# Two waits of TensorE between the first three projections of an attention layer

## The chip, the cores and the metric

The kernel runs on the eight cores of one Trainium2 chip, in two dies of four cores. Each core does the whole network for eight of the 64 sequences and nothing is exchanged between cores. The metric is device time in microseconds (us) of the slowest core.

## The reference

The network is patch embedding, gated delta-rule attention, a mixture of experts, a state-space layer and a last dense layer, each with a residual. All is in float32. The change touches the front of the attention: three projections, each followed by a causal convolution of four taps and a SiLU.

```python
def _causal_dwconv(x, w, b):          # K = 4 taps, depthwise
    ...
    return silu(y)
q = _causal_dwconv(x @ Wq, qcw, qcb)  # x: (64, 32, 256), Wq: (256, 1024)
k = _causal_dwconv(x @ Wk, kcw, kcb)
v = _causal_dwconv(x @ Wv, vcw, vcb)
q, k = _rope(q, cos, sin), _rope(k, cos, sin)
...
o = _delta_rule(q, k, v, alpha, beta, D_param)
```

## The kernel before

A core holds its 256 tokens (8 sequences of 32) as columns, with features on the 128 partitions. The 1024 inner features of the attention are cut in HC = 8 chunks of 128 features, two heads each. Every engine has its own program, written out by hand, and the programs meet at semaphores. For chunk n:

- TensorE `project(n)` (L382) multiplies the normalised tokens by the key, query and value weights: six matmuls of 256 columns, which the trace shows as twelve records. The result lies in one of two pairs of PSUM banks, so `project(n)` with n of 2 or more first waits until chunk n-2 has been copied (`raw_copied` at 3(n-1)).
- ScalarE `raw(n)` copies the three projections into a padded buffer (L535) and then makes, for each of the three kinds, the value of the last tap with its bias (L538). Each of these three counts `raw_copied` up by one. For this the projection must be complete.
- VectorE `tap(n, j)` (L655) adds taps j = 0, 1, 2, each a row of three operations, one a kind. Each operation counts `conv_step` up by one, nine for a chunk. Row 0 needs `raw_copied`, the later rows need the row before.
- ScalarE `silu(n)` (L548) waits for the nine taps, then `square_q(n)` (L554).
- TensorE `exchange(n)` (L392) turns neighbouring features for the rotary embedding; VectorE `rotate(n)` multiplies by cosine (L663) and by sine (L667, which needs the exchange), `add_rotated(n)` adds (L674).
- TensorE `compare(n)` (L402, L410, L418) makes lengths and scores, and ScalarE `keep(n)` stores them.

TensorE issues project(0), project(1), and then for n = 0 to 8 project(n+2), exchange(n), compare(n-1), as far as they exist. ScalarE runs raw(0), raw(1), loads the SiLU table (L583), and then for each n silu(n), keep(n-2), raw(n+2), square_q(n). VectorE runs for each n tap(n, 0), add_rotated(n-2), tap(n, 1), tap(n, 2), rotate(n-1). After the last chunk come the gate projections (L372) on TensorE and a long triangular solve on VectorE, then the output projection, the experts (L1000 and L1017 are their matmuls), the state-space layer and the last layer. SyncE issues the weight loads of the later stages in order, without waiting for the chunks.

Of the kernel before, what the change touches and what calls it, by code (L numbers as in the profile page):

```python
# [230 lines left out]
def phase_attention(nc, mem, ps, dram, loads, moe):  # L231
# [44 lines left out]
    with ExitStack() as ctx:  # L276
# [32 lines left out]
        def proj_banks(n):  # L309
            return ps[:, 2 * (n % 2):2 * (n % 2) + 2, :].rearrange("p b w -> p (b w)")  # L310
# [46 lines left out]
        def _(pe):  # L357
            def gate_inputs():
                for s in range(SUBS):
                    for k in range(KD):  # L360
                        mm = pe.matmul(ps[:, SMALL_BANK, s * 2 * HEADS:(s + 1) * 2 * HEADS],
                                       xn[:, k, s * P:(s + 1) * P], mem.w_ab[:, k, :],
                                       start=(k == 0), stop=(k == KD - 1))
                mm.then_inc(ab_summed, 1)
# [12 lines left out]
            def project(n):  # L377
                if n >= 2:
                    pe.wait_ge(raw_copied, 3 * (n - 1))
                for kind in range(3):  # L380
                    for k in range(KD):
                        mm = pe.matmul(proj_banks(n)[:, kind * N:(kind + 1) * N],  # L382
                                       mem.w_kqv[:, kind, k, n * P:(n + 1) * P], xn[:, k, :],
                                       start=(k == 0), stop=(k == KD - 1))
                mm.then_inc(projected, 1)

            def exchange(n):

                pe.wait_ge(acted_ready, n + 1)
                if n:  # L390
                    pe.wait_ge(rotated, 2 * n)
                pe.matmul(ps[:, TURN_BANK, :], cst["turn"], acted[n % 2][:, 0:2].rearrange("p a b -> p (a b)"),  # L392
                          start=True, stop=True).then_inc(shuffled, 1)

            def compare(n):

                pe.wait_ge(q_squared, n + 1)
                if n == 0:
                    pe.wait_ge(ab_kept, 1)
                for s in range(SUBS):  # L400
                    at = LENGTHS + s * HEADS + 2 * n
                    mm = pe.matmul(ps[:, SMALL_BANK, at:at + 2], q_square[:, s * P:(s + 1) * P], cst["pick2"],  # L402
                                   start=True, stop=True)
                mm.then_inc(lengths_summed, 1)

                if n:
                    pe.wait_ge(score_kept, n)
                    pe.wait_ge(v_kept, n)
                for s in range(SUBS):
                    mm = pe.transpose(ps[:, V_BANK, V_AT + s * P:V_AT + (s + 1) * P], acted[n % 2][:, 2, s * P:(s + 1) * P],  # L410
                                      cst["ident"])
                mm.then_inc(v_turned, 1)
                pe.wait_ge(kq_ready, n + 1)
                for q in range(SEQ):
                    sub, j = divmod(q, SPB)
                    for e in range(2):
                        h = slice(e * DH, e * DH + DH)
                        mm = pe.matmul(ps[j * L:j * L + L, E_BANK + e, sub * 2 * L:(sub + 1) * 2 * L],  # L418
                                       kq[n % 2][h, 0, q * L:(q + 1) * L], kq[n % 2][h, :, q * L:(q + 1) * L],
                                       start=True, stop=True)  # L420
                mm.then_inc(scored, 1)
# [8 lines left out]
            pe.wait_ge(norm.is_normed, 1)  # L430
            gate_inputs()
            project(0)
            project(1)
            for n in range(HC + 1):
                if n + 2 < HC:
                    project(n + 2)
                if n < HC:
                    exchange(n)
                if n:
                    compare(n - 1)  # L440
# [1692 lines left out]
```

## Time and profile before

| what | value |
|---|---|
| median of 3 runs | 295.27 us (295.08 to 295.35) |
| the profiled execution's own time | 294.13 us |
| its span, slowest core (core 2) | 292.0 us |
| spans of the eight cores | 287.7 to 292.0 us |
| TensorE busy | 263.9 us (90%) |
| VectorE busy | 190.2 us (65%) |
| ScalarE busy | 156.2 us (53%) |
| mean granted TensorE clock, core 2 | 0.875 |

The span runs from the first to the last instruction of a core. The granted clock is TensorE's, as a share of full speed: 1.00 is 2.4 GHz, 0.50 is 1.2 GHz. In the rows PE is TensorE's matmuls, PEld its weight loads, DVE is VectorE, ACT is ScalarE, POOL is GpSimd; scratch is the large on-chip buffer and ps_layers the PSUM banks.

### The profile page before, as it was taken

Reading aid. Unit: us, or ns where it says so; the run is one execution under the profiler, and the core shown is the slowest. Engines: PE = TensorE matmul, PEld = TensorE weight load, DVE = VectorE, ACT = ScalarE, POOL = GpSimd, SP = SyncE. Lnnn points to the kernel's source line nnn. Section 1 sums busy time; section 2 is a strip of 40 time slices with the busy share of each in tenths; the row PEclk is TensorE's granted clock in tenths of the full one; section 3 lists DMA queues with packets and bytes.
Section 4 is the critical chain, followed back from the end, with each engine's and each line's share of the span. In section 5 each row is a group of like instructions: output and inputs, shape, how many; then the busy total and the mean of one; then the engine's idle time right before and its main releaser. Section 6 shows DMA issues by size and latency. Waiting matters only on the chain. (4 is left out here: it accounts for less than half of the span.)

```text
span 292.0 us, 5562 instructions; the slowest of 8 cores (287.7 to 292.0 us)
## 1 busy us (share of the span) xinstructions
PE 263.9 (90%) x2199; PEld 213.1 (73%) x2199; DVE 190.2 (65%) x393; ACT 156.2 (53%) x372; POOL 64.5 (22%) x69
## 2 busy tenths in 40 slices
PE   5989799986996789999999999999998979999593
PEld 3868577764783668989999999999998825665152
DVE  0023899999999947215315532475996969998842
ACT  1013986773529526244508111749963596887924
POOL 0010000000000000005503303042473615677610
PEclk9999888887588888888888888899999799999979
DMA  7999999300000000006920020000700003400000
GB/s 150 361 305 332 325 327 324 112 2 0 2 0 1 4 4 0 2 0 168 317 95 0 2 72 2 1 0 17 262 16 0 4 0 92 197 3 0 0 18 18
DMA packets 7035, 25.83 MB, mean 88 GB/s; under 512 B 905, under 2 KB 1745, under 8 KB 6114
## 3 DMA queue, kind: packets, MB, share of 16 engines
q1 hardware_dynamic: 7010, 25.49, 27.3%
q8 instruction: 17, 0.28, 0.4%
q14 instruction: 8, 0.07, 0.1%
HBM read 25.19 MB, written 0.30 MB: 87 GB/s over the span
## 5 line engine op out<-in xcount | busy, mean ns | idle before, releaser
L1413 ACT ACTIVATE scratch<-scratch 128x124 f32<-128x124 f32 x128 | 38.5, 386 | 4.7 <-DVE scratch L1512 2.6
L1512 DVE TENSOR_TENSOR_SCAN scratch<-scratch,ps_layers 128x512 f32<-128x512 f32 x32 | 37.9, 1207 | 2.0 <-ACT ps_layers L1398 1.2
L1245 PE MATMUL ps_layers<-scratch,const 128*128 128x512 f32 x64 | 31.3, 615 | 3.0 <-POOL scratch L1580 3.0
L655 DVE SCALAR_TENSOR_TENSOR scratch<-scratch,vec 128x256 f32<-128x256 f32 x72 | 29.8, 486 | 1.9 <-ACT scratch L538 1.9
L1127 POOL TENSOR_TENSOR scratch<-scratch 128x512 f32<-128x512 f32 x16 | 19.9, 1270 | 47.0 <-DVE scratch L1099 27.5
L382 PE MATMUL ps_layers<-scratch 128*128 128x256 f32 x96 | 25.4, 425 | 0.0
L1550 POOL MEMSET scratch<- 128x48 f32 x1 | 0.1, 148 | 110.7 <-POOLq L276 110.7
L1245 PEld LDWEIGHTS ps_layers<-scratch,const 128*128 128x128 f32 x64 | 11.5, 194 | 17.1 <-issue 9.3
L1580 POOL TENSOR_TENSOR scratch<-scratch,w_up_early 128x512 f32<-128x512 f32 x16 | 17.3, 1090 | 28.2 <-DVE scratch L1512 17.2
L382 PEld LDWEIGHTS ps_layers<-scratch 128*128 128x128 f32 x96 | 19.8, 211 | 4.1 <-issue 0.6
L1099 DVE SCALAR_TENSOR_TENSOR scratch<-scratch,ps_layers 128x512 f32<-128x512 f32 x16 | 10.2, 680 | 14.0 <-ACT scratch L1050 14.0
L1000 PE MATMUL ps_layers<-scratch,w_up_early 128*128 128x128 f32 x128 | 18.3, 301 | 0.0
L1580 POOL TENSOR_TENSOR scratch<-scratch,w_down_early 128x512 f32<-128x512 f32 x15 | 16.4, 1096 | 8.2 <-DVE scratch L1512 8.2
L1017 PE MATMUL ps_layers<-scratch,w_down_early 128*128 128x128 f32 x128 | 17.8, 299 | 0.0
L1108 DVE TENSOR_TENSOR scratch<-scratch,ps_layers 128x512 f32<-128x512 f32 x16 | 10.9, 680 | 10.3 <-PE ps_layers L1000 4.3
L1000 PEld LDWEIGHTS ps_layers<-scratch,w_up_early 128*128 128x128 f32 x128 | 17.2, 216 | 0.3 <-issue 0.2
L1017 PE MATMUL ps_layers<-scratch 128*128 128x128 f32 x128 | 17.1, 293 | 0.3 <-DVE scratch L1108 0.3
L1000 PE MATMUL ps_layers<-scratch 128*128 128x128 f32 x128 | 17.3, 293 | 0.0
L1017 PEld LDWEIGHTS ps_layers<-scratch,w_down_early 128*128 128x128 f32 x128 | 16.7, 211 | 0.4
L1017 PEld LDWEIGHTS ps_layers<-scratch 128*128 128x128 f32 x128 | 16.3, 208 | 0.6 <-DVE scratch L1108 0.5
L1000 PEld LDWEIGHTS ps_layers<-scratch 128*128 128x128 f32 x128 | 16.3, 208 | 0.3
L392 PE MATMUL ps_layers<-scratch,const 128*128 128x512 f32 x16 | 10.1, 719 | 5.3 <-DVE scratch L667 2.7
(225 smaller groups left out, 517.2 us busy)
## 6 DMA issues: line engine op xcount, KB each, us to landing
scratch<-in_Wkqv SPq DMA_DIRECT2D x1, 3072.0 KB, 17.7
scratch<-in_x_and_W SPq DMA_DIRECT2D x4, 512.0 KB, 8.5
w_up_early<-in_W_up SPq DMA_DIRECT2D x4, 512.0 KB, 19.4
w_down_early<-in_W_down SPq DMA_DIRECT2D x4, 512.0 KB, 20.6
scratch<-in_W_up SPq DMA_DIRECT2D x4, 512.0 KB, 9.8
scratch<-in_W_down SPq DMA_DIRECT2D x4, 512.0 KB, 11.0
scratch<-in_Wg SPq DMA_DIRECT2D x1, 1024.0 KB, 20.7
scratch<-in_Wo SPq DMA_DIRECT2D x1, 1024.0 KB, 23.7
```

The source lines that it names most:

```text
L382: mm = pe.matmul(proj_banks(n)[:, kind * N:(kind + 1) * N], mem.w_kqv[:, kind, k, n * P:(n + 1) * P], xn[:, k, :], start=(k == 0), stop=(k ...
L392: pe.matmul(ps[:, TURN_BANK, :], cst["turn"], acted[n % 2][:, 0:2].rearrange("p a b -> p (a b)"), start=True, stop=True).then_inc(shuffled, 1)
L655: dve.scalar_tensor_tensor(own, padded[n % 2][:, kind * SEQ:(kind + 1) * SEQ, j:j + L], tap_weight(kind, n, j), own, ALU.mult, ALU.add).th ...
L1000: mm = pe.matmul(self.ps[:, self.UP[e % 2], m * P:(m + 1) * P], w_up[:, k, m * P:(m + 1) * P], self.norm.xn[i][:, k, :], start=(k == 0), s ...
L1017: mm = pe.matmul(self.ps[:, self.DOWN, c * P:(c + 1) * P], w_down[:, m, c * P:(c + 1) * P], self.acts[e % 2][:, m, :], start=(e == 0 and m ...
L1099: dve.scalar_tensor_tensor(gated, gated, 1.0, self.ps[:, self.GATE[e % 2], :], ALU.add, ALU.mult).then_inc(self.gate_read, 1)
L1108: dve.tensor_tensor(self.acts[s % 2].rearrange("p a b -> p (a b)"), self.gated[s % GATED].rearrange("p a b -> p (a b)"), self.ps[:, self.U ...
L1127: pool.tensor_tensor(self.gated[s % GATED], self.gated[s % GATED], self.shares_sb[i][:, e:e + 1].broadcast_to([P, FC, P]), ALU.mult).then_ ...
L1245: pe.matmul(self.ps[:, self.SUMS, :], self.mem.cst["ident"], self.weighed[(i * STATES + n) % Y_BUFFERS].rearrange("p a b -> p (a b)"), sta ...
L1413: a = act.activation(out[:, c, :, 1:L], self.delta[i].rearrange("p c (q l) -> p c q l", l=L)[:, c, :, 1:L], ACT.Exp, scale=self.neg_a[:, w ...
L1512: dve.tensor_tensor_scan(state, self.factor[s % FACTORS].rearrange("p a b -> p (a b)"), self.input_bank(s), 0.0, ALU.mult, ALU.add).then_i ...
L1580: return engine.tensor_tensor(self.weighed[s % Y_BUFFERS], self.state[s % STATE_BUFFERS], self.rows[i][:, n // 2, 1, n % 2:n % 2 + 1, :].b ...
```

## The change

TensorE gets two more waits. It starts project(1) only when ScalarE has made its first conv value of chunk 0 (`raw_copied` at 1), and project(2) only when VectorE has done the first row of taps of chunk 0 (`conv_step` at 3). Nothing else is changed; no instruction is added on another engine.

```diff
--- before.py
+++ after.py
@@ -430,8 +430,11 @@
             pe.wait_ge(norm.is_normed, 1)
             gate_inputs()
             project(0)
+            pe.wait_ge(raw_copied, 1)
             project(1)
             for n in range(HC + 1):
+                if n == 0:
+                    pe.wait_ge(conv_step, 3)
                 if n + 2 < HC:
                     project(n + 2)
                 if n < HC:
```

## Rows read from the trace of the kernel before

**Rows 1.** The page: its first line, VectorE's share, granted clock in 40 slices.

```profile
span 292.0 us, 5562 instructions; the slowest of 8 cores (287.7 to 292.0 us)
...
PE 263.9 (90%) x2199; PEld 213.1 (73%) x2199; DVE 190.2 (65%) x393; ACT 156.2 (53%) x372; POOL 64.5 (22%) x69
...
PEclk9999888887588888888888888899999799999979
```

**Rows 2.** Order of time, core 2: start us, us, what, count [idle before, releaser].

```profile
25.85 8.35 PE L382 MATMUL ps_layers<-scratch 128*128 128x256 f32 x36
...
28.80 0.82 ACT L535 ACTIVATE scratch<-ps_layers 128x768 f32<-128x768 f32 x1 [0.31 <-PE ps_layers L382]
29.52 1.46 ACT L538 ACTIVATE scratch<-ps_layers,vec 128x256 f32<-128x256 f32 x3
30.10 7.34 DVE L655 SCALAR_TENSOR_TENSOR scratch<-scratch,vec 128x256 f32<-128x256 f32 x18 [1.88 <-ACT scratch L538]
31.33 0.83 ACT L535 ACTIVATE scratch<-ps_layers 128x768 f32<-128x768 f32 x1 [0.35 <-PE ps_layers L382]
...
33.53 1.28 ACT L583 ACT_TABLE_LOAD   x1
34.83 0.84 ACT L548 ACTIVATE scratch<-scratch 128x768 f32<-128x768 f32 x1
...
35.73 1.34 PE L392 MATMUL ps_layers<-scratch,const 128*128 128x512 f32 x2 [1.52 <-ACT scratch L548]
...
37.95 0.69 DVE L667 TENSOR_TENSOR scratch<-ps_layers,const 128x512 f32<-128x512 f32 x1
...
38.55 1.27 DVE L655 SCALAR_TENSOR_TENSOR scratch<-scratch,vec 128x256 f32<-128x256 f32 x3
```

**Rows 3.** Order of time, core 2, the end of the chunks.

```profile
62.34 1.22 PE L392 MATMUL ps_layers<-scratch,const 128*128 128x512 f32 x2
...
64.77 0.70 DVE L667 TENSOR_TENSOR scratch<-ps_layers,const 128x512 f32<-128x512 f32 x1
...
69.66 0.84 ACT L548 ACTIVATE scratch<-scratch 128x768 f32<-128x768 f32 x1 [1.57 <-DVE scratch L655]
```

**Rows 4.** Stretches, core 2: us; busy of PE, PEld, DVE, ACT, POOL; PEclk; DMA; GB/s.

```profile
30.00:32.00 2.00, 2.00 (x10) 1.65 (x10) 1.90 (x5) 1.65 (x4) 0.00 (x0) 1.00 1.04 334
32.00:34.00 2.00, 2.00 (x9) 1.50 (x7) 2.00 (x6) 1.98 (x5) 0.00 (x0) 0.85 1.02 350
...
36.00:62.00 26.00, 26.00 (x221) 19.41 (x221) 26.00 (x59) 18.87 (x42) 0.00 (x0) 0.81 0.66 221
140.00:165.00 25.00, 25.00 (x199) 24.42 (x198) 9.52 (x27) 11.23 (x18) 5.63 (x5) 0.81 0.30 105
165.00:190.00 25.00, 24.94 (x196) 24.08 (x194) 10.85 (x18) 8.25 (x16) 5.00 (x4) 0.81 0.08 23
195.00:220.00 25.00, 25.00 (x224) 24.09 (x224) 19.32 (x27) 20.52 (x60) 12.79 (x12) 1.00 0.26 86
```

**Rows 5.** Short stretches, core 2, TensorE alone: us; busy; PEclk; DMA; GB/s.

```profile
32.00:32.50 0.50, 0.50 (x4) 0.94 0.92 344
32.50:33.00 0.50, 0.50 (x4) 0.81 1.01 377
193.00:193.50 0.50, 0.50 (x6) 0.82 0.00 0
193.50:194.00 0.50, 0.50 (x6) 1.00 0.00 0
```

**Rows 6.** A short stretch, core 0, TensorE alone.

```profile
195.00:195.50 0.50, 0.50 (x7) 1.00 0.00 0
```

**Rows 7.** A stretch of core 0's first projections, TensorE alone.

```profile
25.50:28.50 3.00, 3.00 (x8) 0.50 1.07 386
```

**Rows 8.** Order of time, core 0: ScalarE's copy of chunk 0.

```profile
29.34 0.82 ACT L535 ACTIVATE scratch<-ps_layers 128x768 f32<-128x768 f32 x1 [1.99 <-PE ps_layers L382]
```

**Rows 9.** A stretch of core 5's project(3), TensorE alone.

```profile
35.50:38.50 3.00, 3.00 (x8) 0.50 0.99 264
```

**Rows 10.** Order of time, core 5: project(3), and the second and third row of chunk 2's taps.

```profile
34.92 4.63 PE L382 MATMUL ps_layers<-scratch 128*128 128x256 f32 x12
...
38.37 2.46 DVE L655 SCALAR_TENSOR_TENSOR scratch<-scratch,vec 128x256 f32<-128x256 f32 x6
```

## The prediction

> **What bounds the kernel now.** I read the page first [rows 1]. The span is 292.0 us on the slowest of eight cores; TensorE is busy through most of it, and the line of granted clocks stands near 8 in most of the slices before the last third and near 9 after it. Neither says what the changed stage waits for. So the second view is the order of time on core 2 from 25.5 us [rows 2]. TensorE starts its 36 projection records (chunks 0, 1, 2, twelve each) at 25.85. ScalarE copies chunk 0 from 28.80, its conv values start at 29.52, and VectorE's first tap starts at 30.10. From there 18 taps (two chunks) run in 7.34 us with no idle time between them, and the next row of VectorE follows directly. The rows one VectorE period on, and again at 62 to 70 us [rows 3], show the same thing: VectorE's rows carry no wait, while ScalarE's SiLU of the last chunk at 69.66 waited 1.57 us for the taps. The table by stretches confirms it: from 36 to 62 us VectorE is busy 26.00 of 26.00 us [rows 4]. TensorE is listed as busy all that time too, so it needs a second look: its exchange for chunk 5 starts at 62.34 and takes 1.22 us, and VectorE uses it only at 64.77 [rows 3], 1.2 us later. VectorE leads the stage, TensorE follows with little room.
>
> Last I read the granted clock in short stretches. On core 2 it is 1.00 (the 2.4 GHz level) until 32.4 us, then 0.81, between the two levels, and back at 1.00 from 193.5 us [rows 5]: 161 us at 0.81, with TensorE listed as busy at both edges. Core 0 reaches 1.00 again by 195.0 [rows 6].
>
> **The first wait** (raw_copied 1, ahead of project(1)). In the trace project(1) follows project(0) at once. A projection alone costs 28.80 − 25.85 = 2.95 us from its first record to the start of ScalarE's copy; back to back the next copy starts 31.33 − 28.80 = 2.53 us later, and 0.35 us of that was waiting [rows 2]. In the changed kernel project(1) starts when the first conv value exists, which is when the first tap can start: 30.10. Its copy then starts at 30.10 + 2.95 = 33.05 instead of 31.33, 1.7 us later. The last part of this projection falls past 32.4, where the clock is 0.81: 0.65 us of it takes 1/0.81, so at most 0.15 us more, to 33.2.
>
> VectorE's first tap comes 30.10 − 28.80 = 1.30 us after a copy starts [rows 2], so the first tap of chunk 1 can start at 34.35 to 34.5. Chunk 0's nine taps take half of 7.34 us and end at 30.10 + 3.67 = 33.77. VectorE so stands idle 0.58 to 0.73 us. Its second and third tap follow ScalarE's conv values, which come every 1.46/3 = 0.49 us against 0.41 us a tap (7.34/18): up to 0.16 us more, of which chunk 0 pays the same already. Nothing covers this, as VectorE has no idle time from here to the last chunk. I take **0.75 us** at VectorE, bounds 0.55 and 0.9.
>
> What is queued behind the wait: everything of TensorE. ScalarE's copy of chunk 1 is 1.7 us late, so its table load (33.53) and its SiLU of chunk 0 (34.83) are too; SiLU then starts at 36.6. The exchange, 35.73 − 34.83 = 0.90 us behind it, starts at 37.5 and ends by 38.8. VectorE wanted it at 37.95; with its own 0.75 us it wants it at 38.7. This is a second meeting point within 0.1 us of binding. Later ones have room: 1.2 us at chunk 5 [rows 3], of which the difference of the two delays (1.7 − 0.75) takes 0.95. No load is queued behind TensorE here, and SyncE's and GpSimd's queues get no new wait.
>
> **The second wait** (conv_step 3, ahead of project(2)). It is met when VectorE's first row of three taps is done, 30.10 + 3 × 0.41 = 31.3, or 31.4 with the last tap's own end. TensorE reaches the wait only after project(1), which it began at 30.10 and which takes 2.5 us: 32.6. I cost it at nothing. If project(1) were free of its own wait, the cover would be gone and this wait would hold TensorE for nothing worse than from 30.9 to 31.4. So there is one pause of about 1.5 us, from some 28.6 to 30.1, and a longer one of TensorE ahead of the exchange.
>
> **The price of the clock's lower level.** Core 0 ran 25.5 to 28.5 us at 0.50 (1.2 GHz) [rows 7], and ScalarE there waited 1.99 us for its first copy where core 2 waited 0.31 [rows 2, 8]: 1.7 us for a projection in front of which VectorE is empty. Core 5 ran 35.5 to 38.5 us at 0.50 [rows 9]; its project(3) took 4.63 us instead of some 3.3, yet the taps behind it show no wait [rows 10]. So a low level costs up to 1.7 us in project(1) and nothing in project(3).
>
> **What a shift is worth at the end.** After the last chunk VectorE's chain goes on without TensorE, so 0.75 us passes through to the expert stage. There TensorE sets the pace: from 140 to 190 us it is busy 49.94 of 50 us, with VectorE below half [rows 4]. If the return to 1.00 keeps its distance from the fall, and the fall its time, the shift ends a little smaller (0.75 × 0.81 = 0.6), if both move with the work it stays 0.75. I take 0.7 us. The profiled execution took 294.13 us, 2.1 us around its span; the shift makes it 294.8. The median of the runs is 295.27, 1.14 us above that execution, so the forecast on the median is 295.27 + 0.7 = **296.0 us**, its own range 295.6 to 296.8. A difference of 0.2%, 0.6 us, is about what a measurement of this kernel can tell from none.
>
> **Rivals.**
>
> *The fall of the clock does not come (faster).* The clock falls in core 2's third back-to-back projection, with VectorE and ScalarE at work and 334 to 350 GB/s of loads beside it [rows 4, 5]. A pause of all cores ahead of this could leave it at 1.00 through the expert stage. For it: from 195 to 220 us TensorE is busy 25.00 of 25 us at 1.00 and the clock stays there [rows 4]. Against it: taps, ScalarE, loads and project(1) and (2) then still coincide, from 30.1 to some 35.5 us, longer than the 2.3 us between the first tap and the fall in the trace. Price: at 0.81 it does 199 and 196 records in 25 us each, at 1.00 it does 224 [rows 4], so the same work takes 0.88 of the time; by the clocks alone 0.81. On the 82 us from about 111 to 193 that is 10 to 15.5 us less. With the 0.7 us: 280.5 to 286, middle 283.5. It decides wherever the fall stays away past the start of the expert stage.
>
> *The fall comes later and so does the return.* If the 161 us at 0.81 [rows 5] move along, each us that the fall is put off buys nothing while VectorE leads and costs 0.12 to 0.19 us behind 193.5. A fall 5 to 15 us later gives 0.6 to 2.9 us on top: 296.6 to 299.
>
> *A low level in project(1).* The pause could be followed by the 0.50 clock on one of the slowest cores. Against it: core 2's idle time of 1.52 us ahead of the exchange was not followed by it [rows 2, 4]. Price 1.7 us more: 297.7.
>
> *The pause is hidden.* 295.3. It needs idle time on VectorE between 33 and 70 us, of which the rows show none; only spans that end on another core, with room, speak for it (287.7 to 292.0 [rows 1]).
>
> The Trainium skill, TensorE: Matmul & The Clock Gate, Part 1, describes a peak-current limiter that takes a whole die to 13/16 of the clock once three of its cores run dense matmuls, and holds it while that load lasts. The level agrees with the trace's 0.81. By that rule a pause of 1.5 us changes nothing and the sum stays 296.0; its second half does not agree with the return to 1.00 at 193.5 us with TensorE busy, so I don't lean on it.
>
> **How the numbers follow.** Chances: forecast 0.50; fall stays away 0.24; fall later 0.10; low level 0.08; hidden 0.08. The predicted time is the likeliest case's, 296.0. Leaving out the fast case would leave out more than 2 in 10 together with the tails, so the range goes down to 281.0, into that case, and up to 298.6, most of the later fall. Faster by over 0.2%: the fast case and a little of the hidden one, 0.26. Within 0.2%: the hidden case and the lower part of the forecast, 0.16. Slower: 0.58.
>
> **What would show it.** In the profile after: TensorE idle some 1.5 us between projection records 12 and 13 and none between 24 and 25; ScalarE's second copy near 33.1; one idle time of VectorE of 0.6 to 0.75 us at the first tap of chunk 1 and none at the sine product; the SiLU of chunk 0 near 36.6. The clock line tells the rivals apart: 0.81 from some 32 to 195 us is the forecast, 1.00 between 110 and 190 the fast rival, a fall at 40 or later with a return behind 200 the second. The prediction is wrong if the clock is no longer at 0.81 in the expert stage, or if the exchange for chunk 0 makes VectorE wait as well.

## The result, and the profile after

The changed kernel took 286.24 us (median of five executions, 282.78 to 294.13), the kernel before 295.20 us (295.08 to 295.35). The ratio is 0.965, 95% interval 0.957 to 0.972: 3.5% faster, where 0.24% slower was forecast. Ratios with an interval, here and below, leave out executions in which one group of cores ran at a lower clock than the rest; medians and counts leave nothing out.

The page of the changed kernel, profiled at 282.78 us:

```profile
span 280.7 us, 5563 instructions; the slowest of 8 cores (278.1 to 280.7 us)
...
PE 246.8 (88%) x2199; PEld 195.9 (70%) x2199; DVE 190.4 (68%) x393; ACT 156.2 (56%) x372; POOL 64.6 (23%) x69
...
PEclk9998899998579599999999999999999999999988
```

Beside [rows 1], VectorE and ScalarE did the same work in the same time; TensorE's busy time is 17 us less, and the row of 8s in slices 12 to 26 is a row of 9s from slice 15 on. Stretches of core 2 (us; busy of PE, PEld, DVE, ACT, POOL; granted clock; DMA share; GB/s):

```profile
30.00:32.00 2.00, 2.00 (x11) 1.75 (x10) 2.00 (x5) 0.39 (x1) 0.00 (x0) 1.00 0.95 332
32.00:34.00 2.00, 2.00 (x11) 1.74 (x10) 1.54 (x5) 1.57 (x3) 0.00 (x0) 1.00 1.03 340
36.00:62.00 26.00, 24.34 (x230) 17.85 (x230) 26.00 (x59) 21.39 (x46) 0.00 (x0) 1.00 0.72 230
...
140.00:165.00 25.00, 25.00 (x235) 24.49 (x234) 13.84 (x31) 9.57 (x16) 7.54 (x6) 1.00 0.25 90
165.00:190.00 25.00, 24.67 (x231) 23.17 (x230) 13.32 (x30) 13.27 (x25) 7.47 (x6) 1.00 0.07 23
```

The clock is 1.00 (2.4 GHz) where [rows 4, 5] have 0.81, and in the expert stage TensorE does 235 and 231 records in 25 us instead of 199 and 196: the same work in 0.85 of the time. No core of this execution shows 0.81 for longer than half a microsecond. The changed place itself, core 2 in order of time (this core began its projections 0.6 us earlier than in [rows 2]; L538, L541, L551, L658, L670 are the former L535, L538, L548, L655, L667):

```profile
25.26 2.85 PE L382 MATMUL ps_layers<-scratch 128*128 128x256 f32 x12
...
28.20 0.82 ACT L538 ACTIVATE scratch<-ps_layers 128x768 f32<-128x768 f32 x1 [0.30 <-PE ps_layers L382]
...
29.51 3.77 DVE L658 SCALAR_TENSOR_TENSOR scratch<-scratch,vec 128x256 f32<-128x256 f32 x9 [1.87 <-ACT scratch L541]
...
29.53 5.47 PE L382 MATMUL ps_layers<-scratch 128*128 128x256 f32 x24 [1.43 <-ACT scratch L541]
32.43 0.83 ACT L538 ACTIVATE scratch<-ps_layers 128x768 f32<-128x768 f32 x1 [2.04 <-PE ps_layers L382]
...
33.75 3.77 DVE L658 SCALAR_TENSOR_TENSOR scratch<-scratch,vec 128x256 f32<-128x256 f32 x9 [0.46 <-ACT scratch L541]
...
35.94 0.84 ACT L551 ACTIVATE scratch<-scratch 128x768 f32<-128x768 f32 x1
...
38.04 0.68 DVE L670 TENSOR_TENSOR scratch<-ps_layers,const 128x512 f32<-128x512 f32 x1
```

TensorE pauses 1.43 us after 12 records and then runs 24 in one piece: the second wait never holds. VectorE stands idle 0.46 us at chunk 1, and the sine product of chunk 0 does not wait.

### The profile page after: what moved, and what is told of

The parts are those of the page before. It is cut to its first block and busy times, and to the rows that moved or that the text cites. A ratio compares the mean times of both kernels' runs of the same rounds, so it can differ in the third digit from the quotient of the medians.

```text
span 280.7 us, 5563 instructions; the slowest of 8 cores (278.1 to 280.7 us)
## 1 busy us (share of the span) xinstructions
PE 246.8 (88%) x2199; PEld 195.9 (70%) x2199; DVE 190.4 (68%) x393; ACT 156.2 (56%) x372; POOL 64.6 (23%) x69
## 5 line engine op out<-in xcount | busy, mean ns | idle before, releaser
L658 DVE SCALAR_TENSOR_TENSOR scratch<-scratch,vec 128x256 f32<-128x256 f32 x72 | 29.9, 477 | 4.0 <-ACT scratch L541 4.0
L382 PE MATMUL ps_layers<-scratch 128*128 128x256 f32 x96 | 24.2, 405 | 1.4 <-ACT scratch L541 1.4
L382 PEld LDWEIGHTS ps_layers<-scratch 128*128 128x128 f32 x96 | 18.6, 199 | 5.6 <-ACT scratch L541 2.1
L1003 PE MATMUL ps_layers<-scratch,w_up_early 128*128 128x128 f32 x128 | 16.1, 277 | 0.0
L1020 PE MATMUL ps_layers<-scratch,w_down_early 128*128 128x128 f32 x128 | 16.0, 278 | 0.0
L1003 PE MATMUL ps_layers<-scratch 128*128 128x128 f32 x128 | 15.8, 277 | 0.0
L1020 PE MATMUL ps_layers<-scratch 128*128 128x128 f32 x128 | 15.4, 276 | 0.0
L1003 PEld LDWEIGHTS ps_layers<-scratch,w_up_early 128*128 128x128 f32 x128 | 15.1, 192 | 0.3 <-issue 0.2
L1020 PEld LDWEIGHTS ps_layers<-scratch,w_down_early 128*128 128x128 f32 x128 | 14.9, 192 | 0.4
L1003 PEld LDWEIGHTS ps_layers<-scratch 128*128 128x128 f32 x128 | 14.9, 192 | 0.3
L1020 PEld LDWEIGHTS ps_layers<-scratch 128*128 128x128 f32 x128 | 14.8, 192 | 0.1
```

The costliest lines, as they stand in the source:

```text
L382: mm = pe.matmul(proj_banks(n)[:, kind * N:(kind + 1) * N], mem.w_kqv[:, kind, k, n * P:(n + 1) * P], xn[:, k, :], start=(k == 0), stop=(k ...
L658: dve.scalar_tensor_tensor(own, padded[n % 2][:, kind * SEQ:(kind + 1) * SEQ, j:j + L], tap_weight(kind, n, j), own, ALU.mult, ALU.add).th ...
L1003: mm = pe.matmul(self.ps[:, self.UP[e % 2], m * P:(m + 1) * P], w_up[:, k, m * P:(m + 1) * P], self.norm.xn[i][:, k, :], start=(k == 0), s ...
L1020: mm = pe.matmul(self.ps[:, self.DOWN, c * P:(c + 1) * P], w_down[:, m, c * P:(c + 1) * P], self.acts[e % 2][:, m, :], start=(e == 0 and m ...
```

## The experiments

The first question was whether the pause kept the clock up. Eighteen runs on five chips, each beside the kernel before on the same chip, gave more than that. I call these chips B to F, in the order of the series, and the chip of the result A; its number is not on record, so it may be one of the five. The clock falls and returns in pairs of cores (0 and 1, 2 and 3, 4 and 5, 6 and 7). A pair is counted as fallen where its mean clock over the execution is under 0.90; such pairs lie at 0.89 or less.

| chip | kernel | executions with a fallen pair | fallen pairs | median without one, us |
|---|---|---|---|---|
| A | before | 5 of 5 (by their times) | 4 of 4 in the profile | none |
| A | changed | 1 of 5 | 2 of 20 | 285.65 |
| B | before | 5 of 7 | 7 of 28 | 284.44 |
| B | first wait only | 4 of 4 | 5 of 16 | none |
| B | second wait only | 5 of 5 | 10 of 20 | none |
| B | pause filled, zeros | 4 of 4 | 6 of 16 | none |
| B | pause filled, data | 6 of 6 | 13 of 24 | none |
| C | before | 17 of 17 | 53 of 68 | none |
| C | changed | 4 of 6 | 8 of 24 | 286.34 |
| C | loads held back | 14 of 14 | 29 of 56 | none |
| C | long pause, only ahead of project(2) | 6 of 6 | 11 of 24 | none |
| C | both waits raised | 3 of 7 | 3 of 28 | 288.64 |
| D | before | 1 of 35 | 2 of 140 | 284.89 |
| D | changed | 0 of 13 | 0 of 52 | 286.15 |
| D | pause filled, zeros | 0 of 12 | 0 of 48 | 285.18 |
| D | pause filled, data | 0 of 12 | 0 of 48 | 286.19 |
| D | longer second pause | 0 of 12 | 0 of 48 | 285.31 |
| E | before | 1 of 35 | 2 of 140 | 285.31 |
| E | changed | 0 of 12 | 0 of 48 | 286.00 |
| E | pause filled, zeros | 0 of 12 | 0 of 48 | 286.41 |
| E | pause filled, data | 0 of 12 | 0 of 48 | 285.96 |
| E | both waits raised | 0 of 12 | 0 of 48 | 287.40 |
| F | before | 13 of 23 | 16 of 92 | 285.21 |
| F | changed | 2 of 12 | 4 of 48 | 284.83 |
| F | pause filled, data | 5 of 12 | 6 of 48 | 285.66 |

### Series 1, chip B: one wait, and the pause filled

```diff
             project(0)
+            pe.wait_ge(raw_copied, 1)
             project(1)
```

> Only the first of the two waits (raw_copied 1 ahead of project(1)). In the changed kernel projections 1 and 2 ran back to back (24 records in one piece), so the second wait never held. Theory A, the pause between projections 0 and 1 keeps the granted clock at 1.00: same as the changed kernel, 282 to 287 us, clock 1.00 from 110 to 190 us. Rival B, the two waits act together or the result is chance from run to run: some runs back at 295 us with 0.81 from about 32 us.

295.24 us, 5 of 16 pairs. As the second wait never holds, this is the changed kernel for all that TensorE does, and on this chip it did no better than the kernel before (5 of 7 executions, 7 of 28 pairs). Theory A's 282 to 287 us did not come in any execution.

```diff
+                if n == 0:
+                    pe.wait_ge(conv_step, 3)
                 if n + 2 < HC:
```

> Only the second wait (conv_step 3 ahead of project(2)). By the trace of before project(1) ends at 31.0 us and the third tap at about 31.4, so TensorE pauses some 0.4 us, and project(2) has room on its way to VectorE. Theory A (the pause must be as long as the one of the changed kernel, 1.4 us, and lie before the combined work): the clock falls to 0.81 at about 32 us as before, 295 us. Rival B (any break of the 36 back-to-back records does it): clock stays at 1.00, 282 to 286 us, and half a microsecond less than the changed kernel because VectorE has no idle time at chunk 1.

295.80 us, 10 of 20 pairs, as theory A has it. This short break did not help; it was shorter than expected, 0.03 to 0.26 us by core. In the profile two of the three fallen pairs fell at 30 us, before the break, which came at 31 us.

```diff
             project(0)
+            mem.keep_warm(pe, ps[:, TURN_BANK, 0:IDLE], 3)
+            pe.wait_ge(raw_copied, 1)
             project(1)
```

> Both waits, but TensorE fills the pause between projections 0 and 1 with three matmuls of 256 columns on the zeroed idle tile (1.3 us by the pitch of the keep-warm matmuls). Theory A1, what counts is the load that real data puts on the array: a pause filled with zeros is still a pause, clock 1.00 in the expert stage, 282 to 287 us. Rival A2, what counts is that TensorE stands idle: the clock falls to 0.81 at 32 to 35 us and the time is 295.5 to 296.5 us (before plus VectorE's 0.5 us).

297.78 us, 6 of 16 pairs, a fall in every execution, as rival A2 would have it; but the first-wait kernel, with the pause empty, had one in every execution too.

```diff
             project(0)
+            for kind in range(3):
+                pe.matmul(ps[:, TURN_BANK, 0:N], mem.w_kqv[:, kind, 0, 0:P], xn[:, 0, :], start=True, stop=True)
+            pe.wait_ge(raw_copied, 1)
             project(1)
```

> Both waits, but TensorE fills the pause with three matmuls of 256 columns on real weights and tokens, written to a bank that nobody reads. VectorE and ScalarE see the same delay as in the changed kernel. Theory A (the break in TensorE's real work is the cause): the clock falls to 0.81 at about 32 to 35 us again and the time is 295.5 to 296.5 us. Rival C (the cause is that VectorE's and ScalarE's work of chunk 1 comes 1.1 us later, not TensorE's break): clock stays at 1.00 and the time is 282 to 287 us.

297.02 us, 13 of 24 pairs, against 5 of 16 with the pause empty (one-sided exact test on the pairs 0.13). The two filled kernels also have the second wait. The kernel before itself showed the surprise of this series: its seven executions ranged from 283.42 to 297.16 us, two of them with no fallen pair. So whether a pair falls changes from one execution to the next, and single runs prove nothing. The filled kernels fell late, at 42 to 43 us, where 32 to 35 had been expected. Core 2 of the one with zeros (us; TensorE busy; clock; DMA share; GB/s):

```profile
30.00:42.00 12.00, 10.04 (x44) 1.00 1.01 327
43.50:70.00 26.50, 25.39 (x280) 0.81 0.35 117
198.00:203.00 5.00, 5.00 (x38) 0.82 0.03 7
203.00:210.00 7.00, 7.00 (x69) 1.00 0.51 145
```

It fell at about 43 us and returned at 203, again some 160 us later. A fall that comes later returns later, and there is more than one place to fall.

### Series 2, chip C: the changed kernel again, loads, places and doses

> The changed kernel itself again, beside the kernel before on one chip. In the four runs so far on this chip the clock fell to 0.81 pair by pair (cores 0 and 1, 2 and 3, 4 and 5, 6 and 7), in 1 of 4 pairs per execution of the kernel before (7 of 28), and one fallen pair sets the time at 293 to 297 us. Theory A (the pause makes a fall rarer): at most 1 fallen pair in 10 and most executions at 282 to 287 us, against 2 of 7 of the kernel before. Rival D (a fall is chance that the pause does not change; the chip decides how often): 2 to 3 fallen pairs in 10 here as before, times spread over 283 to 297 us, no difference from the kernel before that can be told.

295.52 us against 294.75, ratio 0.973 (0.954 to 0.992): unclear at 2%, and it sets two executions without a fall beside four of the kernel before with three or four fallen pairs. 8 of 24 pairs fell against 53 of 68, and two of six executions had no fall where the kernel before had none such in 17. That is under half of the kernel before's share, though far from theory A's 1 in 10, as this chip makes more falls than the last. The median hides this, as one fallen pair of four is enough for 293 us. In the profiled execution, cores 6, 0 and 2 in turn (TensorE alone):

```profile
12.50:13.00 0.50, 0.50 (x3) 0.82 0.90 344
...
150.00:173.00 23.00, 23.00 (x184) 0.81 0.03 8
...
174.00:180.00 6.00, 6.00 (x61) 1.00 0.02 8
```

```profile
30.00:34.00 4.00, 4.00 (x19) 1.00 0.97 335
...
150.00:173.00 23.00, 23.00 (x184) 0.81 0.01 3
195.00:200.00 5.00, 5.00 (x43) 1.00 0.03 7
```

```profile
150.00:173.00 23.00, 22.93 (x214) 1.00 0.08 24
```

Core 6 fell at 12.5 us, in the token projections, long before the changed place; core 0 at 35 us; core 2 not at all. The pause can act only on the falls that come after it.

```diff
         def _(sp):
+            sp.wait_ge(raw_copied, 9)
             for w, name, sem in ((mem.w_a, "W_A", loads.a), (mem.w_b, "W_B", loads.b)):
```

> The kernel before, without the two waits, but SyncE holds the expert and state-space loads back (13 issues) until chunk 2's conv values exist, some 38 us; until the loads issued before them are through, the stage is as it was. Theory A (TensorE's unbroken records are what brings the fall): as many fallen pairs as before, about 1 in 4. Rival E (the fall needs the loads at 330 GB/s beside the projections): hardly a fallen pair, nearly all executions at 282 to 286 us.

292.31 us, 29 of 56 pairs: fewer than 53 of 68, but no execution without a fall. Core 2 of its profile:

```profile
26.00:31.00 5.00, 5.00 (x25) 4.29 (x24) 2.71 (x9) 3.47 (x10) 0.00 (x0) 1.00 0.95 340
31.00:33.00 2.00, 2.00 (x11) 1.75 (x10) 2.00 (x6) 2.00 (x4) 0.00 (x0) 1.00 0.12 49
33.00:38.00 5.00, 3.22 (x11) 1.97 (x10) 5.00 (x13) 4.86 (x9) 0.00 (x0) 0.82 0.00 0
```

The loads had dropped from 340 to 49 GB/s at 31 us, and the clock fell at 33 all the same. So the fall does not need the loads to run when it comes, and rival E as stated is out. Its other two fallen cores, 6 and 7, fell at 30.6 us with the loads still running, and the share of pairs is lower than before; that the loads add to the odds stays open.

This kernel also gives the price of a fall, as it has TensorE's order of before and, in one execution, four cores of each kind. From the first tap to VectorE's last sum of the last layer (L1661) the cores 0, 1, 4, 5 took 244.6 to 246.5 us, the fallen 2, 3, 6, 7 took 256.9 to 258.3: **12.0 us** a fall, in the means.

```diff
+                if n == 0:
+                    pe.wait_ge(conv_step, 9)
                 if n + 2 < HC:
```

> Projections 0 and 1 back to back, and project(2) waits for all nine taps of chunk 0 (conv_step 9), a pause of about 2.8 us by the trace of before, where VectorE does not need TensorE. Theory A1 (any long enough pause does it): at most 1 fallen pair in 10, 281.5 to 286 us, and executions without a fall are 0.5 us shorter than the changed kernel's. Rival A2 (only a pause after the first projection does it) or rival D (chance): 2 to 3 fallen pairs in 10 and 293 to 297 us.

294.44 us, 11 of 24 pairs, all six executions with a fall: theory A1 missed. But the pause comes late. In the profile cores 0 and 1 fell at 12.5 us, and cores 6 and 7 at 30.5 us, before their pause. Core 6, TensorE alone:

```profile
30.00:30.50 0.50, 0.50 (x4) 1.00 0.86 328
30.50:31.00 0.50, 0.38 (x2) 0.84 1.02 344
31.00:33.00 2.00, 0.00 (x0) 0.81 1.05 326
```

So this run says little on whether a pause that comes in time would help.

```diff
             project(0)
+            pe.wait_ge(raw_copied, 3)
             project(1)
...
+                if n == 0:
+                    pe.wait_ge(conv_step, 9)
                 if n + 2 < HC:
```

> Double the dose: project(1) waits for all three conv values of chunk 0 (raw_copied 3, 1 us more pause), project(2) for chunk 0's nine taps (conv_step 9). VectorE loses 1 us more than in the changed kernel at chunk 1. Theory A: no fallen pair, all executions 283 to 288 us. Rival D (chance): 2 to 3 fallen pairs in 10, 294 to 298 us.

289.17 us, ratio 0.980 (0.971 to 0.990, unclear at 2%), 3 of 28 pairs, where theory A had none. Only the first pause grew, from 1.43 to 2.34 us: the nine taps were done when project(1) was, and TensorE's idle time ahead of project(2) is at most 0.03 us on any core. More pause, fewer falls; but without a fall it takes 288.64 us. The rows of core 4 show why:

```profile
28.56 3.77 DVE L658 SCALAR_TENSOR_TENSOR scratch<-scratch,vec 128x256 f32<-128x256 f32 x9 [1.88 <-ACT scratch L541]
29.49 7.04 PE L382 MATMUL ps_layers<-scratch 128*128 128x256 f32 x24 [2.34 <-ACT scratch L541]
35.28 2.19 DVE L658 SCALAR_TENSOR_TENSOR scratch<-scratch,vec 128x256 f32<-128x256 f32 x5 [2.94 <-ACT scratch L541]
```

The clock dropped to 0.50 (1.2 GHz) behind the longer pause, the two projections took 7.04 us instead of 5.47, and VectorE stood idle for 2.94 us. Seven of the eight cores show such a stretch within 1.3 us of the end of the pause.

### Series 3, chip D: a chip on which hardly anything falls

> The changed kernel a third time, as the yardstick of this series. On the chip of the second series the kernel before had a fallen clock in 53 of 68 core pairs (never an execution without one), the changed kernel in 8 of 24. Theory A (rarer falls): again under half of the kernel before's share, and more executions under 289 us than the kernel before has. Rival D (chance): the same share as before.

286.15 us against 284.89, ratio 1.005 (1.001 to 1.009): half a per cent slower, the same at 2%.

> The pause filled with three matmuls on zeros, again, now beside the changed kernel on one chip. Theory A1 (real data on the array count, idle or zeros are alike): the share of fallen pairs of the changed kernel. Rival A2 (idle counts): the share of the kernel before. Executions with no fallen pair: 282 to 287 us in either case.

285.18 us, ratio 1.002 (0.998 to 1.005).

> The pause filled with three matmuls on real data, again, beside the changed kernel on one chip. The first time half of the pairs fell (13 of 24) where the kernel before had 7 of 28. Theory A: the share of the kernel before or more, 295 to 297 us. Rival C (VectorE's and ScalarE's work coming later is the cause, not TensorE's break): the share of the changed kernel.

286.19 us, ratio 0.998 (0.993 to 1.003).

```diff
             project(0)
+            pe.wait_ge(raw_copied, 1)
             project(1)
...
+                if n == 0:
+                    pe.wait_ge(conv_step, 9)
```

> The changed kernel with its second wait made to hold: project(2) waits for chunk 0's nine taps (conv_step 9) instead of three, some 1.3 us more pause at a place where VectorE does not need TensorE. Theory A (more pause, fewer falls): fewer fallen pairs than the changed kernel, between its share and the 3 of 28 of the double dose, and executions without a fall no longer than the changed kernel's (within 0.3 us). Rival: the exchange for chunk 0 is late and VectorE waits at its sine product, 0.5 to 1 us more, or a 0.50 clock after the longer pause costs more than the rarer falls give.

285.31 us, ratio 1.001 (0.997 to 1.004). The second wait now holds for 0.94 us on every core and costs nothing that can be seen. Nothing fell for long here. The four profiles of this series do show short falls, and they differ. Between 30 and 40 us, 0 of 4 pairs fell in the changed kernel and 0 in this one, but 2 with zeros in the pause and 3 with data in it, for up to 6 us, one pair for 15. Core 4 of the changed kernel, of the one with zeros and of the one with data (TensorE alone):

```profile
34.50:35.50 1.00, 0.24 (x2) 1.00 0.90 328
```

```profile
34.50:35.50 1.00, 0.63 (x3) 0.81 0.92 299
```

```profile
34.50:35.50 1.00, 0.73 (x3) 0.81 0.97 352
```

### Series 4, chip E: short falls

> The changed kernel a fourth time. In the third series, on another chip, the clock hardly fell even for the kernel before (2 of 140 core pairs), and the changed kernel was 0.5% slower than it. Theory F (the pause makes the fall rarer where a chip's clock falls, and costs VectorE's half microsecond where it does not): on a chip where the kernel before has a fall in most executions, less than half of its share of fallen pairs; on a chip where it has none, 1.000 to 1.008 times its time. Rival D (chance): the same share of fallen pairs.

286.01 us against 285.32, ratio 1.004 (1.0005 to 1.008). The repeats of the two filled kernels (edits as in series 1) and of the long pauses:

> The pause filled with matmuls on zeros. On a chip where the clock falls: theory A1 (real data on the array count), the changed kernel's share of fallen pairs; rival A2 (idle counts), the share of the kernel before. On one where it does not: the changed kernel's time within 0.3%.

286.41 us, ratio 1.002 (0.998 to 1.006).

> The pause filled with matmuls on real data. On a chip where the clock falls: theory A, the share of fallen pairs of the kernel before or more; rival C (the delay of VectorE and ScalarE is the cause), the changed kernel's share. On one where it does not: the changed kernel's time within 0.3%.

285.96 us, ratio 1.003 (0.999 to 1.007).

> Both pauses made longer (raw_copied 3, conv_step 9), again. On a chip where the clock falls: under 2 fallen pairs in 10 (3 of 28 in the second series), most executions at 287 to 289 us. On one where it does not: 1.5 to 3 us longer than the kernel before, since VectorE stands idle 1 to 3 us at chunk 1.

287.40 us, ratio 1.008 (1.004 to 1.011). Here the clock did fall. Core 6 of the kernel with data in its pause:

```profile
30.00:32.00 2.00, 2.00 (x11) 1.00 1.09 365
33.00:36.00 3.00, 1.40 (x5) 0.79 0.98 321
40.00:60.00 20.00, 20.00 (x214) 1.00 0.62 215
```

In this series it came back within 6 us, in one pair after 15. Chips D and E differ from A, B and C in how long a fall lasts more than in whether it comes: six of the eight cores of this execution fell between 32 and 35 us. Of the four profiles of this series, the changed kernel had 1 of 4 pairs fallen between 30 and 40 us (two pairs of it had also fallen at 14 us, ahead of the changed place), both waits raised 0, zeros in the pause 2, data in it 3. The time of both waits raised, 2.1 us over the kernel before, is as expected.

### Series 5, chip F: lasting falls in some executions

> The changed kernel a last time. In the fourth series, on a fourth chip, the clock fell in short stretches of 3 to 5 us and came back at once, and the changed kernel took 1.004 times the time of the kernel before. Theory F: where falls last 161 us, fewer than half the kernel before's share of fallen pairs; where they are short, 1.003 to 1.006 times its time. Rival D: where falls last, the same share.

285.29 us against 291.84; the ratio, here of executions without a fallen pair, is 0.999 (0.996 to 1.003). Of all executions, 2 of 12 had a fall against 13 of 23. The two took 307.51 and 311.16 us, longer than any of the kernel before.

> The pause filled with matmuls on real data, a last time. Where falls last 161 us: theory A (TensorE's break is the cause), the share of fallen pairs of the kernel before or more; rival C (the other engines' delay), the share of the changed kernel beside it. Where falls are short: within 0.3% of the changed kernel.

287.06 us, 5 of 12 executions, 6 of 48 pairs: between the two, and too few to set it apart from either (one-sided exact test against the changed kernel 0.19, against the kernel before 0.32).

### What follows

**Does the pause make lasting falls rarer?** The changed and the unchanged kernel met on A, C and F with lasting falls. Executions with a fall: 7 of 23 against 35 of 45, and each chip points the same way. If executions are independent, an exact test with the chips kept apart gives 0.003 one-sided for C and F alone, where both ran in one series. The first-wait kernel on B speaks against it (4 of 4 against 5 of 7); with it in the changed kernel's place the value is 0.02. A longer pause went with fewer falls (53 of 68, 8 of 24, 3 of 28 pairs on C), but on C the kernel with held loads and the one with the late pause had fewer fallen pairs than the kernel before as well (29 of 56, 11 of 24). So it is supported, and not shown, that the pause makes lasting falls rarer. The ratios on A and C (0.965, 0.973, 0.980) set executions without a fall beside executions with three or four fallen pairs: they price the fall and not the pause.

**Is it TensorE's own break?** The filled kernels delay VectorE and ScalarE as the changed one does. With lasting falls they met it only on F, with too few executions; on B they met the first-wait kernel (6 of 16 and 13 of 24 pairs against 5 of 16), which settles nothing. The short falls on D and E lean towards the break: in one profile of each kernel, 10 of 16 pairs fell between 30 and 40 us with the pause filled, 1 of 16 with it empty (changed, longer second pause, both waits raised). By executions that is 4 of 4 against 1 of 4, one-sided 0.07, and on F neither profile has a fall. Zeros and data differ little there (4 of 8 and 6 of 8 pairs). This stays open too.

Nine executions out of some 300, of the kernel before too, took 300 to 311 us, with one to four pairs at 290 to 309 us; none of them is profiled, and I have no cause.

## Why the prediction was wrong

**The step that failed** is the premise of the forecast that the clock's fall stays where it was. I gave its staying away 0.24, and argued against it that VectorE, ScalarE, the loads and two projections would still coincide, for longer than before. The runs show that the coincidence is no trigger that must fire: with the same work the clock falls in some pairs and not in others, at 12.5, 30 to 36 or 42 to 43 us, and the pause seems to move the odds. Why a pair falls in one execution and not in the next stays open. One trace of before, with all four pairs fallen, and times within 0.3 us of each other made it look fixed. On chips D and E, where no fall lasts, the kernel did get slower, by 0.5% and 0.4%.

**The price of that rival** was 10 to 15.5 us. Measured: 12.0 us a core, and the medians on A differ by 9.0. The time given for it, 280.5 to 286 us, holds the 285.65 us of A's executions without a fall.

**The delay of the forecast, 0.75 us at VectorE.** Idle at chunk 1: 0.46 us, forecast 0.58 to 0.73. The first tap comes 4.24 us after chunk 0's first (33.75 − 29.51), as forecast (4.25 to 4.4); but chunk 0's nine taps took 3.77 us alone, where I had halved the 18 and got 3.67. The rest of the delay appears elsewhere. From the first tap to the transposition of the scores, the kernel with TensorE's order of before and the changed one on cores that did not fall:

```profile
31.42 7.34 DVE L656 SCALAR_TENSOR_TENSOR scratch<-scratch,vec 128x256 f32<-128x256 f32 x18 [1.88 <-ACT scratch L539]
```

```profile
79.21 1.25 DVE L733 STREAM_TRANSPOSE scratch<-scratch 128x1024 f32<-128x1024 f32 x1 [0.30 <-ACT scratch L560]
```

```profile
77.99 1.25 DVE L735 STREAM_TRANSPOSE scratch<-scratch 128x1024 f32<-128x1024 f32 x1 [0.31 <-ACT scratch L562]
```

79.21 − 31.42 = 47.8 us with the order of before (core 4, loads held back) against 77.99 − 29.51 = 48.5 us changed (core 2): 0.7 us, the size forecast. The forecast was for cores whose clock falls all the same. The closest pair of those is core 6 of the first-wait kernel, which fell at 35.9 us, and core 2 of the kernel before:

```profile
31.54 3.77 DVE L656 SCALAR_TENSOR_TENSOR scratch<-scratch,vec 128x256 f32<-128x256 f32 x9 [1.87 <-ACT scratch L539]
```

```profile
79.24 1.25 DVE L733 STREAM_TRANSPOSE scratch<-scratch 128x1024 f32<-128x1024 f32 x1
```

```profile
77.08 1.25 DVE L732 STREAM_TRANSPOSE scratch<-scratch 128x1024 f32<-128x1024 f32 x1 [0.24 <-ACT scratch L559]
```

79.24 − 31.54 = 47.7 us against 77.08 − 30.10 = 47.0 us: again 0.7. The other three fallen cores of that profile took 48.7 to 49.6 us, each with a longer or further stretch at 0.50: up to 1.9 us more than core 6. The end-to-end price on D and E was 0.5% and 0.4%, 1.3 and 0.7 us in the medians without a fall, and nothing on F; 0.7 us (0.24%) lies within all three intervals.

**The second wait** at nothing: right. **The SiLU of chunk 0** 6.5 us after the first tap: 6.43. **The sine product of chunk 0** meets the exchange within 0.1 us: it did not wait on core 2. On a core that had fallen and was at 0.50 during the exchange (core 0 on chip C) it waited 0.41 us.

**Fall later, return later**: this rival did not decide, but its mechanism is shown (12.5 to 174, 35 to 195, 43 to 203 us). **A low level in project(1)** did not occur in the changed kernel's profile: cores 0 and 5 show 0.50 from 26.6 to 30.1 us, but that is project(0), ahead of the pause, as on core 0 of the kernel before; project(1) and (2) take 5.47 us there as on core 2. It did occur with the pause of 2.34 us.

The Trainium skill, TensorE: Matmul & The Clock Gate, Part 1, describes the limiter as taking a whole die to 13/16 of the clock and holding while the load lasts. The level, 0.81, agrees. In the runs here single pairs of cores fell, a lasting fall ended after some 161 us under full load, and on chips D and E most falls ended within 6 us; the measurements decide.

## What to carry to other kernels

Where a stretch of the granted clock begins at one place and ends a fixed time later with the engine still busy, treat it as an event with odds and not as a property of the stage: price the case that it does not come, and look at every core of every execution, since one trace shows one draw. Check in each variant that its pause comes before the fall and that the wait really holds; two of the variants here failed on that. Count the fallen pairs and the executions without a fall, and repeat on another chip: the same edit was 0.965 of the time on one chip and 1.005 on another. A pause ahead of a burst of matmuls costs what the engines behind it lose, here 0.7 us of VectorE's time; before it is kept, ask which share of the chips it will run on shows lasting falls.

## What the runs showed of the hardware

- The granted clock falls to 0.81 and returns pair by pair; all four pairs, some or none may fall in an execution of one and the same kernel.
- A lasting fall holds for about the same time wherever it begins, 159 to 163 us in the 19 pairs profiled. On two other chips falls at the same place last up to 6 us, with two pairs at 15.
- The kernel before had fallen pairs in 78% (C), 25% (B), 17% (F) and 1.4% (D, E) of pairs, by the mean clock, which does not count the short falls.
- Without a fall TensorE has more idle time between chunks (24.34 of 26 us busy against 26.00), and behind them its clock is at 0.50 for longer; that the one brings the other is not tested. Core 2 of the changed kernel and of the kernel before, TensorE alone:

```profile
65.50:81.50 16.00, 14.12 (x128) 0.50 0.00 1
```

```profile
65.50:81.50 16.00, 12.90 (x134) 0.68 0.00 1
```
